# Graph network layer, one core: last LSTM state written in fp32, with identity products at three places of TensorE

**Profiler page.** One profiled execution on the slowest core, in us unless ns is written; L12 is line 12 of the kernel. 1 busy time (PEld: TensorE's weight loads), 2 busy tenths in 40 slices (PEclk: granted clock), 3 DMA queues, 4 the chain that ended last, 5 costly groups with the idle time before them and its releaser, 6 DMA issues.

```text
span 445.7 us, 8770 instructions
## 1 busy us (share of the span) xinstructions
PE 402.0 (90%) x2317; PEld 327.5 (73%) x2317; DVE 330.2 (74%) x866; ACT 317.7 (71%) x626; POOL 239.7 (54%) x250
## 2 busy tenths in 40 slices
PE   2799999998999999999999999997699987869964
PEld 1578888876688888999999899996677644423343
DVE  3788999786667576766566676668889999857766
ACT  3557777776977776876687787774388877869544
POOL 2446666678565555555455565557887887200000
PEclk9999999999999999999999999999899999989988
DMA  7710000000000000000000000000000000000018
GB/s 266 312 25 1 0 0 0 1 1 0 1 0 0 1 1 0 0 1 0 1 1 0 1 2 0 1 1 0 2 0 1 1 1 0 0 0 1 0 52 325
DMA packets 3625, 11.20 MB, mean 25 GB/s; under 512 B 784, under 2 KB 1168, under 8 KB 3216
## 3 DMA queue, kind: packets, MB, share of 16 engines
q1 hardware_dynamic: 3600, 10.90, 6.5%
HBM read 6.71 MB, written 4.19 MB: 24 GB/s over the span
## 4 chain that ended last, share of the span: by engine, by line
PE 53%; DVE 20%; issue 14%; ACT 5%; POOL 5%; DVEq 1%; DMA 1%; POOLq 0%; ACTq 0%
PE ps L947 14%; PE ps L949 13%; PE ps L948 13%; PE ps L941 8%; PE ps L968 3%; DVE st L652 2%; DVE X L869 2%; DVE gates L805 2%; DVE half L658 2%; DVE st L888 2%; POOL gates L473 2%; PE ps L1061 1%; ACT f_in L524 1%; ACT gates L529 1%; POOL rstd L412 1%
## 5 line engine op out<-in xcount | busy, mean ns | idle before, releaser
L529 ACT ACTIVATE gates<-ps,lstm_bias 128x512 f32<-128x512 f32 (+2 forms) x264 | 139.4, 567 | 42.3 <-PE ps L949 38.3
L805 DVE TENSOR_TENSOR gates<-gates 128x336 f32<-128x336 f32 (+2 forms) x72 | 50.9, 707 | 57.0 <-ACT gates L547 57.0
L947 PE MATMUL ps<-h_hi,w_hi 128*128 (+3 forms) x264 | 86.2, 327 | 1.9 <-ACT gates L529 1.9
L948 PE MATMUL ps<-h_lo,w_hi 128*128 (+3 forms) x264 | 83.7, 317 | 0.0
L949 PE MATMUL ps<-h_hi,w_lo 128*128 (+3 forms) x264 | 83.7, 317 | 0.0
L947 PE MATMUL ps<-rec_hi,w_hi 128*128 (+3 forms) x240 | 80.2, 334 | 3.2 <-DVE rec_lo L751 3.2
L949 PE MATMUL ps<-rec_hi,w_lo 128*128 (+3 forms) x240 | 79.0, 329 | 0.0
L948 PE MATMUL ps<-rec_lo,w_hi 128*128 (+3 forms) x240 | 78.8, 328 | 0.0
L466 POOL TENSOR_TENSOR rec_lo<-gates,rec_hi 128x256 f32 (+5 forms) x48 | 44.5, 927 | 40.1 <-DVE rec_hi L809 40.1
L947 PEld LDWEIGHTS ps<-h_hi,w_hi 128*128 128x128 f32 x264 | 50.3, 190 | 7.5 <-issue 2.4
L473 POOL TENSOR_TENSOR gates<-gates 128x256 f32<-128x256 f32 (+2 forms) x48 | 46.2, 963 | 12.2 <-ACT gates L529 11.5
(11 more groups left out here) (102 smaller groups left out, 759.6 us busy)
## 6 DMA issues: line engine op xcount, KB each, us to landing
out<-X SPq DMA_DIRECT2D x6, 512.0 KB, 2.7
X<-x SPq DMA_DIRECT2D x2, 1024.0 KB, 13.9
c<-lstm_w SPq DMA_DIRECT2D x1, 1792.0 KB, 10.1
X<-x SPq DMA_DIRECT2D x3, 512.0 KB, 8.6
out<-X SPq DMA_DIRECT2D x4, 256.0 KB, 2.1
X<-x SPq DMA_DIRECT2D x2, 256.0 KB, 2.8
graph_sb<-graph SPq DMA_DIRECT2D x1, 256.0 KB, 4.2
lin_sb<-lin_w SPq DMA_DIRECT2D x2, 128.0 KB, 2.2
```

What stands on the lines that cost most here:

```text
L529: nc.scalar.activation(dst, ps[:, k_bank, 0:n], func, bias=bias).then_inc(done, 1)
L805: nc.vector.tensor_tensor(gates[:, q, O_, 0:n], gates[:, q, O_, 0:n], gates[:, q, G_, 0:n], ALU.mult).then_inc(hid_ready, 1)
L947: nc.tensor.matmul(out_at, w_hi[:, m, w], hi, start=start, stop=False)
L948: nc.tensor.matmul(out_at, w_hi[:, m, w], lo, start=False, stop=False)
```

**Starting point.**

- time, median of 3 (lowest, highest): 447.71 us (447.37, 448.1)
- the profiled execution: time, span: 447.52 us, 445.7 us
- busy share PE, DVE, ACT, POOL: 90%, 74%, 71%, 54%
- 200 to 250 us: PE, DVE, ACT, POOL busy, granted clock: 49.96, 32.21, 36.88, 26.80 of 50 us, 1.00
- 300 to 320 us: 13.13, 15.67, 9.36, 15.72 of 20 us, 0.91
- 350 to 360 us: 9.47, 9.38, 8.43, 8.17 of 10 us, 1.00
- 370 to 380 us: 8.35, 9.79, 7.35, 7.45 of 10 us, 1.00
- 390 to 400 us: 6.51, 5.54, 6.44, 1.09 of 10 us, 0.83
- 340 to 360 us, mean of one: gather L485 into `pre`, into `u`: 2262 ns, 2119 ns
- same, cast L812 into `h_hi`; L658: 330 ns; 482 ns

**Task.**

```python
h = relu(layernorm(x))
h = relu(einsum('ts,bsh->bth', adj, h @ Wg0 + bg0))
h = relu(einsum('ts,bsh->bth', adj, h @ Wg1 + bg1))
for p in (1, 2, 3, 4):
    nw = 128 // p
    last = lstm_last(Wih[p-1], Whh[p-1], bih[p-1], bhh[p-1], h[:, :nw*p].reshape(64*nw, p, 128))
    h = h.at[:, arange(nw)*p + p-1].set(last)
x = x + h
h = relu(layernorm(x))
agg = einsum('nm,bmd->bnd', A_hat, h).reshape(-1, 128)     # A_hat: adj + I, scaled by degrees
h = relu(batchnorm(agg @ W1.T + b1))                       # over 8192 rows
x = x + batchnorm(h @ W2.T + b2)
```

**Change tried.**

- The last step's hidden product (`LAST`) is written once, in fp32, by VectorE into `turned`, a ring of twelve tiles already laid out by batch. Its cast to a high part and GpSimd's low part are gone.
- GpSimd's gather becomes `turn`: it sums high and low of the other three positions of each window of four. Eight turns are made during the last steps of the recurrence (after the second job of a pair), eight in the closing stage, one for every second tile. The loops that hold them are unrolled, on all engines in the closing stage.
- TensorE's transposes wait for the turn and for the hidden product.
- The ring lies over weights of p = 2 and 3, which are no longer read by then; the weights of p = 4 lie elsewhere.
- `keep_busy` issues products of the identity with itself into a bank that nobody reads: 16 at the start, 12 ahead of the second linear layer, 13 ahead of the output transposes.

```diff
@@ -29,6 +29,7 @@
 NG = NB // GB
 SKIPS = 4
 EPS = 1e-5
+TURNED = 12
 W_EARLY, W_LATE = (0, 6), (1, 2, 3, 4, 5)
 W_ORDER = W_EARLY + W_LATE
 W_AT = (2, 3, 14, 15, 16, 17, 18)
@@ -149,19 +151,24 @@
         rec_hi = sb("rec_hi", [P, NG, GB * 64], f32r)
         rec_lo = sb("rec_lo", [P, NG, GB * 64], f32r)
         c = sb("c", [P, NG, GB * 64])
-        w_hi = sb("w_hi", [P, 7, 4 * P], f32r)
-        w_lo = sb("w_lo", [P, 7, 4 * P], f32r)
+        w4_hi = sb("w4_hi", [P, 2, 4 * P], f32r)
+        w4_lo = sb("w4_lo", [P, 2, 4 * P], f32r)
         w_raw = c[:, :, :].rearrange("p g n -> p (g n)")[:, 0:7 * 4 * P].rearrange("p (m n) -> p m n", m=7)
         gates = sb("gates", [P, 2, 4, TC])
         cell1, hid1 = gates[:, 1, F_, :], c[:, W_EARLY[-1], :]
         f_in = sb("f_in", [P, TB, P])
         agg = sb("agg", [P, TC])
-        pre1 = sb("pre1", [P, TB, P])
         h1 = sb("h1", [P, TB, P])
+
+        turned = nc.alloc_sbuf_tensor_at("turned", [P, TURNED, TC], f32, offset=nc.sbuf_base)
+        turned_at = nc.sbuf_base
+        w_hi = sb("w_hi", [P, 5, 4 * P], f32r)
+        w_lo = sb("w_lo", [P, 5, 4 * P], f32r)
         u2 = sb("u2", [P, TB, P])
+        spare = sb("spare", [P, TB, P])
+        assert nc.sbuf_base == turned_at + TURNED * TC * 4
         h0_hi = rec_hi[:, NG - 1, :]
         h0_lo = rec_lo[:, NG - 1, :]
-        hsum = (pre1, u2)
         agg2 = (agg[:], h1[:, :, :].rearrange("p b t -> p (b t)"))
         xn = c[:, NG - 1:NG, :]
         zt = gates[:, 0]
@@ -297,6 +309,15 @@
 
             bank = 4 * job.q + F_
             return ps[:, bank:bank + 1, 0:GB * windows(STAGES[job.k][0])]
+
+        def by_entry(a, order):
+
+            return a.rearrange(f"p ({order}) -> p b w s", b=TB, s=SKIPS)
+
+        def last_positions(g):
+
+            at = 2 * g % TURNED
+            return turned[:, at:at + 2, :].rearrange("p u (b w s) -> p u w b s", b=TB, s=SKIPS)[:, :, :, :, SKIPS - 1]
 
         def tile_by_batch(h, t):
 
@@ -318,19 +339,22 @@
             for i in range(NT, NT + n_stages - 1):
                 body(i, i - NT + 1, n_stages - 1)
 
-        def lstm_slots(engine, slot):
+        def lstm_slots(engine, slot, unrolled_from=len(RUNS)):
 
 
             prev = None
-            for body, n, start in RUNS:
+            for r, (body, n, start) in enumerate(RUNS):
                 def pair(i, prev):
                     for q in range(2):
                         job = job_at(body, start, i, q)
                         slot(job, prev, (body, n))
                         prev = job
                 pair(0, prev)
-                if n > 1:
+                if r >= unrolled_from:
+                    for i in range(1, n):
+                        pair(i, job_at(body, start, i - 1, 1))
+                elif n > 1:
                     with engine.Fori(1, n) as i:
                         pair(i, job_at(body, start, i - 1, 1))
                 prev = job_at(body, start, n - 1, 1)
@@ -351,11 +375,12 @@
                 for u in range(2):
                     n = 2 * i - 4 + u
                     tile(n, u, 0, min(n, n_stages - 1) if isinstance(n, int) else n_stages - 1, last_job(i))
-            peeled = 2 + (n_stages + 1) // 2
+            peeled = NG if unrolled else 2 + (n_stages + 1) // 2
             for i in range(2, peeled):
                 iteration(i)
-            with engine.Fori(peeled, NG) as i:
-                iteration(i)
+            if not unrolled:
+                with engine.Fori(peeled, NG) as i:
+                    iteration(i)
             for n in range(2 * NG - 4, NT + n_stages - 1):
                 tile(n, n % 2, max(0, n - NT + 1), n_stages - 1, None)
 
@@ -464,8 +489,6 @@
                     lo_at, hi_at = positions(h_lo, g, p, s), positions(h_hi, g, p, s)
                     hid = by_window(gates[:, q, O_, 0:n], p)
                 nc.gpsimd.tensor_tensor(lo_at, hid, hi_at.bitcast(f32), ALU.subtract).then_inc(hid_lo_ready, 1)
-                if job.k == LAST:
-                    pool.wait_ge(hid_lo_ready, job.number + 1)
 
             def input_gate(job):
                 n, q = GB * windows(STAGES[job.k][0]), job.q
@@ -476,29 +499,36 @@
             def slot(job, prev, run):
                 if STAGES[job.k][1] > 0:
                     input_gate(job)
-                if prev:
+                if prev and prev.k != LAST:
                     low_part(prev)
-            prev = lstm_slots(pool, slot)
-
-
-            def gather(t, u):
-                nc.gpsimd.tensor_tensor(hsum[u][:], tile_by_batch(h_hi, t).bitcast(f32),
-                                        tile_by_batch(h_lo, t).bitcast(f32), ALU.add).then_inc(hsum_ready, 1)
-
-            def rstd_and_gather(n, u, first, last, job):
-                if first == 0 and not (isinstance(n, int) and n + 1 >= NT):
-                    at_least(pool, back_done, n)
-                    gather(n + 1, 1 - u)
-                if isinstance(n, int) and n == 0:
-                    low_part(prev)
-                if job and u == 1:
-                    low_part(job)
+                if job.q == 1 and early_turn(job) is not None:
+                    turn(early_turn(job))
+
+            def early_turn(job):
+
+                if (job.k, job.g) == (LAST, 1):
+                    return 7
+                if not isinstance(job.g, int) or job.k < LAST - 2 or job.g < 3 and job.k == LAST - 2:
+                    return None
+                return (job.g - 3) // 2 if job.k == LAST - 2 else 3 + job.g // 2
+
+            def turn(t):
+
+                at_least(pool, back_done, t - TURNED + 1)
+                nc.gpsimd.tensor_tensor(by_entry(turned[:, t % TURNED, :], "b w s")[:, :, :, 0:SKIPS - 1],
+                                        by_entry(flat_tile(h_hi, t), "w s b")[:, :, :, 0:SKIPS - 1].bitcast(f32),
+                                        by_entry(flat_tile(h_lo, t), "w s b")[:, :, :, 0:SKIPS - 1].bitcast(f32),
+                                        ALU.add).then_inc(turned_ready, 1)
+            lstm_slots(pool, slot, RUN_TURNS)
+
+            def rstd_and_turn(n, u, first, last, job):
+                if first == 0 and n % 2 == 0:
+                    turn(NT // 2 + n // 2)
                 if first <= 1 <= last:
                     pool.wait_ge(ln_stats, NT + n)
                     pool.wait_ge(f_ready, NT + n - 1)
                     rstd_and_shift(NT + n - 1)
-            gather(0, 0)
-            closing_loop(input_gate, rstd_and_gather, pool, 2)
+            closing_loop(input_gate, rstd_and_turn, pool, 2, unrolled=True)
 
             for j in range(H1 + 1):
                 pool.wait_ge(bn_var, j + 1)
@@ -552,7 +582,7 @@
                 n = GB * windows(p)
                 for m, gt in enumerate(gate_order(s)):
                     if gt != F_:
-                        at_least(act, {I_: c_ready, G_: hid_ready, O_: hid_lo_ready}[gt], buffers_used)
+                        at_least(act, {I_: c_ready, G_: hid_ready, O_: hid_lo_ready if prev or job.k < LAST else hid_ready}[gt], buffers_used)
                     act.wait_ge(gate_done, job.gates + m + 1)
                     gate(4 * q + gt, forget_bank(job)[:, 0, :] if gt == F_ else gates[:, q, gt, 0:n], func_of(gt),
                          lstm_bias[:, 4 * (p - 1) + gt:4 * (p - 1) + gt + 1], n,
@@ -802,6 +832,11 @@
                 n = GB * windows(p)
                 dve.wait_ge(o_ready, job.number + 1)
                 dve.wait_ge(tanh_ready, job.number + 1)
+                if job.k == LAST:
+                    at_least(dve, back_done, 2 * g - TURNED + 2)
+                    nc.vector.tensor_tensor(last_positions(g), by_window(gates[:, q, O_, 0:n], p),
+                                            by_window(gates[:, q, G_, 0:n], p), ALU.mult).then_inc(hid_ready, 1)
+                    return
                 nc.vector.tensor_tensor(gates[:, q, O_, 0:n], gates[:, q, O_, 0:n], gates[:, q, G_, 0:n],
                                         ALU.mult).then_inc(hid_ready, 1)
                 dve.wait_ge(hid_ready, job.number + 1)
@@ -886,7 +921,7 @@
                                 batchnorm(0, st1[:, 0, :, :], vec1_sb, 0)
                             dve.wait_ge(y_ready, H1 * t + k + 1)
                         nc.vector.bn_stats(st1[:, k, ds(t, 1), :], y[:, k, ds(t, 1), :]).then_inc(y_stats, 1)
-            closing_loop(cell, aggregate, dve, 6)
+            closing_loop(cell, aggregate, dve, 6, unrolled=True)
             scale_and_shift(0, vec1_sb, 0)
             dve.wait_ge(y_stats, H1 * NT)
             batchnorm(1, st1[:, 1, :, :], vec1_sb, 1)
@@ -932,6 +967,13 @@
             adjT_mov = adj_sb[:, 1, :]
 
+            def keep_busy(bank, n):
+
+                for _ in range(n):
+                    nc.tensor.matmul(ps[:, bank, 2 * P:3 * P], ident[:], ident[:], start=True, stop=True)
+
+            pe.wait_ge(ident_ready, 2)
+            keep_busy(7, 16)
             pe.wait_ge(graph_loaded, 16)
 
```

(34 more changed lines are left out.)

**Forecast.** TensorE was taken as the bound up to 307 us. Gains of 2 and 1 us (start), 2.5 (rounds), 2.8 (tail), 1.3, 0.4 and 0.5 (identity products), together 10.5, against 0.8 in the recurrence, gave 438.0 us, range 433.5 to 443.0.

**Effect.** Run time went down by 2.5%.

The kernel after the change takes 437.13 us (median of 4, 435.88 to 438.91) against 447.65 us before: ratio 0.9749, 95% interval 0.9729 to 0.9769, 10.5 us less. The profiled execution took 437.34 us, its span is 435.6 us.

What follows compares the result with a forecast made beforehand.

Steps and rivals of the forecast that it cites:

- VectorE and GpSimd hold each other up: Closing stage, 307 to 392 us: beside a 2.14 us GpSimd gather VectorE's hidden product takes 1.97 us, otherwise 0.68.
- Start of the closing stage: Start of the closing stage: second transposes no longer wait for a gather, about 2 us, and 1 us of low clock.
- Full rounds: Five full rounds of 10.0 us in the closing stage: TensorE, busy 9.47, lets only about 0.5 us each through, 2.5 us.
- Tail: Last four tiles of the closing stage: a tiny sum of 0.90 us falls to about 0.17, 2.8 us over four tiles.
- Identity products: Give back some 1.3 us before the second-layer products, 0.4 before the output transposes and 0.5 at the start.
- Price in the recurrence: Recurrence: early gathers disturb VectorE, whose hidden product ends 1.3 us before the gate needing it; costs 0.8 us.

**Why the prediction was right.**

The time is 437.13 us where 438.0 was forecast, inside 433.5 to 443.0. The main cause is that the change took work from GpSimd and VectorE in the closing stage: VectorE's cast of each last job, GpSimd's low part, and a quarter of each of GpSimd's gathers. The number that shows it: with that work alone put back, read by nobody (a cast on VectorE, a low part per job and a quarter-size sum per tile on GpSimd), in a kernel that had otherwise the change, but all its turns inside the closing stage, the time went from 438.24 to 446.08 us, which leaves of the whole gain only what the identity products bring.

- **VectorE and GpSimd hold each other up.** Right. The three tiny sums of each tile's variance, unchanged themselves, took 1.06 us together in full rounds before and 0.48 after. BATCH_NORM_STATS2, which has one input, took 0.68 us per 512 columns in both. The Trainium skill, "SBUF — State Buffer", section "Who interferes with whom", says that a VectorE instruction with two SBUF inputs contends with a GpSimd instruction that reads SBUF, and that whoever issues first gets the shared ports for its whole instruction while the other is fully blocked. The traces agree: after the change a sum of 128x4 that began 0.05 us behind a turn of 1.60 us took 1.57 us, and ended with it.
- **What the stretched sums cost.** In the last tiles they count in full: from tile 12 to tile 15 the distance of the additions to `X`, less the sums between them, is 8.93 to 8.96 us in the traces before and after and in those of all experiments. In a full round it depends on what else VectorE has to do. Where the sums alone were stretched (all turns inside the stage, 2.48 us of sums in a round) a round took 9.69 us, where the cast alone was put back 9.56, and where both came together 9.98 before and 10.05 with all the work put back. TensorE is busy 9.72 of 10 us in the first two, and no trace has a round shorter than 9.54 us.
- **Start of the closing stage, 3 us forecast.** The mechanism was right, the term a little small: from 300 us to the addition of tile 4 it took 27.57 us before and 22.83 after, 4.7 us less, where the start and the first two rounds were to bring 4.0. The second transposes waited 2.29 us for a gather before and 1.74 us for VectorE's addition after. Low clock is part of it: the granted clock was 0.91 in 300 to 320 us and 0.83 in 320 to 330 us before; after, it was 0.83 in 310 to 320 us alone. How the 4.7 us divide between the gather, the stretched operations and the clock was not measured.
- **Full rounds, 0.5 us each.** Right: the last three went from 10.09 to 9.58 us (30.26 and 28.73 over three). VectorE shed about 1.2 us of busy time a round and TensorE, busy 9.47 of 10 us before, let only 0.5 through; it is now busy 9.73. Between tiles 6 and 10 alone a round is 9.97 us before and 9.56 after. With the cast put back alone rounds did not grow, and even with all turns inside the stage three of them took 28.83 us.
- **Tail, 2.8 us.** The mechanism was right, the term a little large: 2.4 us measured (21.70 to 19.33 us from tile 10 to tile 15), 1.74 of them in the sums, where the forecast had all of it; the other 0.64 are mostly the cast and its wait, as the rest stays within 0.1 us of its old length with the cast back (15.88 us, against 15.98 before and 15.34 after). The forecast had every sum undisturbed after the change; one still took 1.57 us, beside the last turn. 0.36 us of the gain is lost again ahead of the batch norm.
- **Identity products, 2.2 us.** The places were right, the size at the start was wrong. Ahead of the second linear layer 0.95 us came back (forecast 1.3). Ahead of the output it was 0.5 (forecast 0.4) in the kernel after the change, but nothing to speak of in the kernel before with the same products (18.71 us against 18.76), so what that term is worth stays open. At the start 0.5 us was forecast; the traces with them reach the same instruction of ScalarE, its 133rd ACTIVATE, at 107.8 to 108.3 us and those without at 109.0 to 110.4, 1.6 us apart in the mean. Taken out of the kernel after the change all of them together cost 2.65 us, put alone into the kernel before they brought 2.4 us.
- **Price in the recurrence, 0.8 us.** Too high: from that 133rd ACTIVATE to 300 us it is 191.23 us before and 191.55 after, and kernels without early turns lie between 191.2 and 191.5. A hidden product was stretched to 1.26 us beside a turn of 1.59 us, where it took 0.68 before; the 0.58 us are less than its slack of 1.3 us. Every other product, which took 0.68 to 0.69 us before, now took 0.43 to 0.44. The same turns made late cost 1.1 us more in all, within the uncertainty of the two ratios (0.9749 and 0.9777).

The sum came out well partly because misses cancelled. The closing stage gave 8.3 us in the two traces, as forecast, with 0.7 us too little in the start's term against 0.4 too much in the tail's and 0.4 lost ahead of the batch norm. The start of the kernel and the recurrence together were forecast to cost 0.3 us and gave 0.4; the second linear layer fell short by 0.35 (1.3 less 0.95). That these cancelled is luck.

Not the cause: unrolled loops (447.81 us for the kernel before with them, ratio 0.9993), the cast by itself (1.2 us at most) and the early place of the turns (about 1 us). How the 7.8 us divide between the low part, the quarter-size sum and the cast was not measured further; two thirds of them lie at the start of the stage (5.1 us in the traces), where low clock has a part. The first batch norm starts 0.36 us later behind its last tile in the kernels without the cast: VectorE pauses 0.45 us between the last statistics and the aggregate after the change, and 0.11 us with the cast back. Why it does stays open.

**What to carry to other kernels.**

When VectorE and GpSimd share a stage, look at VectorE's smallest operations: a sum of 128x4 that takes 0.5 us in the mean where it takes 0.16 elsewhere shows that they block each other, though GpSimd is idle a fifth of the time. Whether that costs anything is a second question: take the distance between two tiles and subtract the stretched operations. Where the rest is the same in every kernel (8.93 to 8.96 us for three tiles here) each stretch counts in full; where the distance itself stays the same, another engine sets it. Count what a relief is worth by the next engine's busy time in that stage, here TensorE's 9.47 of 10 us, and not by the time that was shed. Holes of TensorE of about 4 us ahead of a chain of matmuls can be filled with products that nobody reads, if they end before the real ones are due.

**What was not expected of the hardware.**

- With the identity products from 1.57 us on, TensorE's first real products (eight passes of 128x128) took 1.13 us (at 8.81 us) instead of 2.04 (at 8.48 us). The trace before has a granted clock of 1.00 for 0 to 10 us all the same, so the durations are the better witness there. It was worth 1.6 us near 108 us, although VectorE waited 3.45 us for `X` in that stretch before the change. The Trainium skill, "TensorE: Matmul & The Clock Gate", section "What's actually happening", says that the lower clock is the default state and that activity lifts it; the traces agree.
- The time of the same kernel moves with the clock: the four runs after the change had mean granted clocks of 0.999, 0.995, 0.992 and 0.987 and took 435.88, 436.93, 437.34 and 438.91 us. The place of the low stretches differs between kernels: from 300 to 330 us the trace without identity products shows 1.00 throughout and takes 21.80 us up to tile 4, that of the whole change has 0.83 in 310 to 320 us and takes 22.83. So a difference of 1 us between two profiles of the closing stage may be clock alone.
- A cast with one input was also stretched, from 0.33 to 2.11 us beside a gather of 2.20 us before (at 311.71 us), so one input alone is no safeguard; operations that read PSUM, as the addition to `X` (0.68 us), were not.
